# Second layernorm's statistics in the attention loop, two MLP output banks, and the third gelu block's low part on GpSimd, in a Swin block kernel

## The chip, the cores and the metric

The kernel runs on one core of one Trainium2 chip. The metric is the device time of one execution in microseconds (us), median of three runs. A profiled execution has its own time and its own span (from the first to the last instruction); the stretches below are counted from the start of that span. The engines are TensorE (PE, with PEld for its weight loads), VectorE (DVE), ScalarE (ACT), GpSimd (POOL) and SyncE (SP). A name with a q (ACTq, PEq) is the engine's sequencer.

## What is computed

One Swin transformer block on x of shape (16, 56, 56, 48), with shifted windows of 7x7 tokens, 6 heads of 8 channels and a hidden layer of 192:

```python
xs = roll(layernorm(x) * g1 + b1, (-3, -3))       # then cut into windows of 49 tokens
q, k, v = split(xs @ qkv_w + qkv_b)
attn = softmax(q * scale @ k.T + rpb + mask)
x1 = x + roll_back((attn @ v) @ proj_w + proj_b)
h = gelu((layernorm(x1) * g2 + b2) @ fc1_w + fc1_b)   # exact gelu
out = x1 + h @ fc2_w + fc2_b
```

## The kernel before

The 1024 windows are cut into 64 units of 16 windows (784 tokens). A unit's tokens lie as 7 groups of 112 (so a tile of a unit is 112 partitions by 7 by 48). Values that enter a matmul are split in a high and a low 16-bit part, and the products of both are summed; such a low part is made by one engine subtracting the high part from the value.

The kernel has two phases, each a block in which every engine runs its own list of instructions; semaphores alone order the engines among each other, and between the phases all engines meet.

**Attention phase** (`attention_phase`, L300). Every engine's `step(t, ...)` works on several units at once: first layernorm of unit t+2 and t+3, projections of t+1, scores of t, softmax and product with v of t-1 and t-2, output projection of t-3. The residual x1 stays in SBUF (`xres`, one slot per unit). Places that matter here:
- POOL (L386 to L417): eight low parts of the probabilities (`pl`, L389), the centring (`xc`, L207), the reciprocal root of the variance as a power (`rstd`, L232), the scaling (`xn`, L237), then the low part of the attention output (`otok`, L415), which waits for ACT's high part (L507).
- ACT: the exponentials (`p`, L456), the high parts (`KM`, L431, `OT`, L468, `xtok`, L243 and others).
- DVE: the row maxima (L777), the low parts (`KA`, `QAB`, `xtok` L247), the normalization (`on`, L793), the masked copies `QAg` (L771), the residual (`xres`, L846) from the output projection in one PSUM bank (`lin`), 48 columns a group.

**MLP phase** (`mlp_phase`, L920). Again one step a unit; units 3 to 56 run in a hardware loop of two steps an iteration, the others are written out. In step t:
- ACT: high part of the normalized tokens of unit t+2 (`htok` or, for every other unit, `xtok`, L977), then the gelu of the three hidden blocks of unit t (`gel`, L967: 448, 336 and 448 columns), the square of the centred unit t+4 (`sq`, L213) ahead of the third one, then the DMA that transposes the tokens of t+2 (L989). Ahead of the third gelu it waits for DVE's low part of the tokens (`s_xlo`).
- DVE: low part of gelu block 0 (`gl`, L1049), low part of the tokens of t+2 (L1057), low part of block 1, sum and mean of unit t+5 (L193, L197), low part of block 2, sum of squares and variance of t+4 (L218, L222), then the output of unit t-1 (`ybuf`, L1074) from PSUM bank 6.
- POOL: centring of t+4 (L207), `rstd` and scaling of t+3 (L232, L237).
- PE: the two hidden layers' products of unit t (L1003 to L1009, 8 matmuls), then those of the output of unit t-1 (L1016 to L1026, 44 matmuls into bank 6), which wait for the low parts and for DVE to have read bank 6.

So the second layernorm's statistics are made in the MLP phase, from `xres`.

Of the kernel before, what the change touches and what calls it, by code (L numbers as in the profile page):

```python
# [12 lines left out]
EPS = 1e-5  # L13
# [6 lines left out]
CH = 7  # L20
# [36 lines left out]
GW = HTOK + FULL - PT  # L57

# [27 lines left out]
def swin_block_kernel(nc, x, weights, gains, shifts, w2, b2, rpb, headrow_d, grow_d, maskt, ident, onescol, out):  # L86
# [3 lines left out]
    with ctx:  # L90
# [9 lines left out]
        nmean = sb("nmean", [PT, CH], f32)  # L100
# [10 lines left out]
        wh = sb("wh", [HL, WCOLS], f16)  # L111
        wl = sb("wl", [HL, WCOLS], f16)
# [62 lines left out]
        s_OT = sem("OT_ready")  # L175
        s_pads = sem("mlp_pads_ready")
# [3 lines left out]
        s_gl = sem("gelu_low_ready")  # L180
        s_y = sem("y_full")
# [8 lines left out]

        def ln_sum(dve, u, n):
# [3 lines left out]
        def ln_mean(dve, n):  # L195
            dve.wait_ge(s_sum, n)
            nc.vector.tensor_scalar(nmean[:, :], ssum[:, :], -1.0 / C, None, ALU.mult).then_inc(s_mean, 1)  # L197

        def ln_mean_scalar(act, n):
            wait(act, s_xc, n - 1)  # L200
            act.wait_ge(s_sum, n)
            nc.scalar.activation(nmean[:, :], ssum[:, :], ACT.Copy, scale=-1.0 / C).then_inc(s_mean, 1)

        def ln_centre(pool, u, par, n):
            wait(pool, s_xn, n - 2)
            pool.wait_ge(s_mean, n)
            nc.gpsimd.tensor_tensor(xc[par][:, :, :], x_of(u), nmean[:, :].unsqueeze(2).to_broadcast([PT, CH, C]),  # L207
                                    ALU.add).then_inc(s_xc, 1)
# [10 lines left out]

        def ln_variance(dve, n):  # L220
            dve.wait_ge(s_sqsum, n)
            nc.vector.tensor_scalar(var[:, :], sqsum[:, :], 1.0 / C, EPS, ALU.mult, ALU.add).then_inc(s_var, 1)  # L222
# [44 lines left out]
        w2f = sba("w2f", [128, 3, C], f32)  # L267

# [26 lines left out]
        OT = sba("OT", [HL, TOK + FULL - PT], f16)  # L295

# [3 lines left out]
        def attention_phase(e, step, weights, tables):  # L300
# [20 lines left out]
            for t in range(UNITS - 4, UNITS + 3):  # L321
                step(t, t % 2, True)
# [52 lines left out]
        def _(pool):  # L375
# [10 lines left out]
            def step(t, par, late):  # L386
# [37 lines left out]
        def _(act):  # L424
            def step(t, par, late):
# [40 lines left out]
                if exists(t - 3):  # L466
# [17 lines left out]
                if exists(t + 3):  # L484
                    ln_mean_scalar(act, t + 4)
# [33 lines left out]
        def _(pe):  # L519
# [6 lines left out]
            def step(t, par, late):  # L526
# [39 lines left out]
                def out_piece():  # L566
# [146 lines left out]
        def _(dve):  # L713
# [26 lines left out]
            def step(t, par, late):  # L740
# [75 lines left out]
                if exists(t):  # L816
                    rmax(4)
                if exists(t - 2):
# [24 lines left out]
                if exists(t - 3):  # L843
                    dve.wait_ge(s_out, done(t - 3))
                    y = lin[0:PT, 0:CH * C].rearrange("p (c n) -> p c n", n=C)
                    nc.vector.scalar_tensor_tensor(x_of(t - 3), y, 1.0 / (SO * SWT), x_of(t - 3),  # L846
# [3 lines left out]
            def prepare_weights():  # L850
# [17 lines left out]
                for g in range(G):  # L868
# [6 lines left out]
                link(nc.vector.scalar_tensor_tensor(wl[:, WF1:WCOLS], w32[:, WF1:WCOLS], SWT, wh[:, WF1:WCOLS],  # L875
                                                    ALU.mult, ALU.subtract))
# [32 lines left out]
        ybuf = [sb(f"ybuf{i}", [PT, CH * C], f32) for i in range(2)]  # L909

# [9 lines left out]
        def mlp_phase(e, step):  # L920


            for t in range(-5, 3):
# [23 lines left out]
        def _(pool):  # L947
            def step(t, par):
                n = t + 5 + UNITS
# [9 lines left out]
        def _(act):  # L959
            def step(t, par):  # L960
# [9 lines left out]
                n = t + 5 + UNITS  # L970
                if isinstance(t, int) and t == 0:
                    act.wait_ge(s_pads, 2)
                if exists(t + 2):
                    act.wait_ge(s_xn, n - 2)
                    if exists(t):
                        act.wait_ge(s_hT[par], hT_landed(t, par))  # L976
                    nc.scalar.activation(htok[par][:, :, 0:C], xn[:, :, :], ACT.Copy, scale=SX).then_inc(s_xhi, 1)  # L977
# [4 lines left out]
                if exists(t + 4):  # L982
                    ln_square(act, par, n)
                if exists(t + 2):
                    act.wait_ge(s_xlo, n - 2)
                if exists(t):
                    gelu(2)
                if exists(t + 2):
                    act.dma_start_transpose(hT[par][:, :, :], htok[par][:, :, :].rearrange("p c n -> p (c n)"))\  # L989
                      .then_inc(s_hT[par], 16)  # L990
            mlp_phase(act, step)
# [3 lines left out]
        def _(pe):  # L995
            def step(t, par):
# [15 lines left out]
                if exists(t - 1):  # L1012
                    pe.wait_ge(s_gl, 3 * t)
                    wait(pe, s_yo, t - 1)
                    y = banks[6][:, 0:CH * C]
# [4 lines left out]
                    for c in range(CH):  # L1020
                        k, at = c // 4, (c % 4) * PT
                        dst = banks[6][:, c * C:(c + 1) * C]
# [10 lines left out]
        def _(dve):  # L1033
            nc.vector.memset(htok[1][:, :, 2 * C:HL], SX)
# [10 lines left out]
            def step(t, par):  # L1045
# [6 lines left out]
                n = t + 5 + UNITS  # L1052
                if exists(t):
                    split(0)
                if exists(t + 2):
                    dve.wait_ge(s_xhi, n - 2)
                    nc.vector.scalar_tensor_tensor(htok[par][:, :, C:2 * C], xn[:, :, :], SX, htok[par][:, :, 0:C],  # L1057
                                                   ALU.mult, ALU.subtract).then_inc(s_xlo, 1)
# [130 lines left out]
```

## Time and profile before

| | |
|---|---|
| median of three runs | 1101.79 us (1100.09 to 1103.23) |
| profiled execution: its time, its span | 1103.58 us, 1101.80 us |
| attention phase, to the last residual | 0 to 833.3 us, one unit each 12.1 us in the loop |
| MLP phase | from 833.3 us, first gelu at 853.8 us, one unit each 3.84 us in the loop |
| busy in the MLP loop, of 100 us (900 to 1000) | DVE 94.8, POOL 84.3, PE 78.3, ACT 56.6 |
| busy in the attention loop, of 180 us (600 to 780) | PE 171.9, DVE 153.8, ACT 147.9, POOL 137.5 |

Busy time says how much of a stretch an engine worked, not whether the others waited for it. In a timeline each row has start, duration, engine, line and what is written from what; "x2" merges two instructions; the bracket tells how long the engine had been idle and which instruction ended its wait. Instructions of one engine overlap a little: the next may start up to 0.1 us before the one ahead ends.

### The profile page before, as it was taken

Reading aid. Unit: us, or ns where it says so; the run is one execution under the profiler, and the core shown is the slowest. Engines: PE = TensorE matmul, PEld = TensorE weight load, DVE = VectorE, ACT = ScalarE, POOL = GpSimd, SP = SyncE. Lnnn points to the kernel's source line nnn. Section 1 sums busy time; section 2 is a strip of 40 time slices with the busy share of each in tenths; the row PEclk is TensorE's granted clock in tenths of the full one; section 3 lists DMA queues with packets and bytes.
Section 4 is the critical chain, followed back from the end, with each engine's and each line's share of the span. In section 5 each row is a group of like instructions: output and inputs, shape, how many; then the busy total and the mean of one; then the engine's idle time right before and its main releaser. Section 6 shows DMA issues by size and latency. Waiting matters only on the chain. (4 is left out here: it accounts for less than half of the span.)

```text
span 1101.8 us, 45568 instructions
## 1 busy us (share of the span) xinstructions
PE 948.9 (86%) x16004; PEld 753.7 (68%) x16004; DVE 915.0 (83%) x2136; ACT 775.7 (70%) x1730; POOL 810.7 (74%) x971
## 2 busy tenths in 40 slices
PE   0489999999999999999999999999992877777777
PEld 0267878887888778788878887887871445554444
DVE  5678888888888888888888888888855999999997
ACT  0468887887788788878878887887852555555554
POOL 6257777777777777777777777777764888888884
PEclk9989999999999999999999999999995799999999
DMA  1022222222222222222222222222210333334333
GB/s 53 28 70 69 69 75 70 62 73 72 66 64 75 72 61 69 74 68 61 73 72 66 65 75 72 61 76 75 55 45 15 80 89 91 93 90 94 91 89 87
DMA packets 139237, 77.32 MB, mean 70 GB/s; under 512 B 105923, under 2 KB 138980, under 8 KB 139190
## 3 DMA queue, kind: packets, MB, share of 16 engines
q1 hardware_dynamic: 86966, 63.83, 21.9%
q10 hardware_dynamic: 52224, 12.85, 6.1%
q8 instruction: 30, 0.49, 0.2%
q14 instruction: 17, 0.14, 0.0%
HBM read 10.48 MB, written 9.63 MB: 18 GB/s over the span
## 5 line engine op out<-in xcount | busy, mean ns | idle before, releaser
L389 POOL TENSOR_TENSOR pl<-p 113x294 f16<-113x294 f32 x512 | 348.3, 692 | 47.1 <-ACT p L456 35.6
L232 POOL TENSOR_TENSOR rstd<-var,mhalf 112x7 f32<-112x7 f32 x128 | 193.1, 1509 | 94.6 <-ACT var L227 81.9
L456 ACT ACTIVATE p<-banks 113x294 f32<-113x294 f32 x512 | 214.8, 419 | 51.3 <-PE banks L631 41.0
L615 PE MATMUL banks<-Qh,KAg 128*128 128x147 f16 x2048 | 218.4, 228 | 0.0
L777 DVE TENSOR_REDUCE rowmax<-banks 113x12 f32<-113x588 f32 x256 | 192.6, 752 | 10.2 <-PE banks L598 8.7
L615 PEld LDWEIGHTS banks<-Qh,KAg 128*128 128x128 f16 x2048 | 167.1, 97 | 31.1
L631 PE MATMUL banks<-Vb,p 113*128 113x36 f16 x3072 | 175.5, 180 | 0.5 <-POOL pl L389 0.5
L584 PE MATMUL banks<-bs_h,idt 113*128 113x294 f16 x512 | 146.1, 293 | 30.8 <-DVE QAg L771 25.1
L631 PE MATMUL banks<-Vb,pl 113*128 113x36 f16 x1536 | 162.8, 180 | 0.0
L631 PEld LDWEIGHTS banks<-Vb,p 113*128 113x128 bf16 x3072 | 156.5, 97 | 0.7 <-POOL pl L389 0.7
L584 PE MATMUL banks<-bt_h,idt 113*128 113x294 f16 x512 | 148.5, 290 | 3.8 <-DMA Qh<-mT 3.8
L598 PE MATMUL banks<-KAh,QAg 128*128 128x147 f16 x1024 | 148.2, 230 | 0.0
L584 PE MATMUL banks<-bt_l,idt 113*128 113x294 f16 x512 | 147.8, 289 | 0.0
L415 POOL TENSOR_TENSOR otok<-on,otok 113x384 f16<-113x384 f32 x64 | 59.4, 929 | 94.2 <-ACT otok L507 94.2
L207 POOL TENSOR_TENSOR xc<-xres,nmean 112x336 f32<-112x336 f32 x128 | 105.0, 820 | 29.8 <-DVE nmean L197 25.8
L631 PEld LDWEIGHTS banks<-Vb,pl 113*128 113x128 f16 x1536 | 125.2, 96 | 0.0
L967 ACT ACTIVATE gel<-banks 128x448 f32<-128x448 f32 (+1 forms) x192 | 90.5, 505 | 41.8 <-DVE xtok L1057 24.3
L598 PEld LDWEIGHTS banks<-KAh,QAg 128*128 128x128 f16 x1024 | 100.9, 98 | 25.8 <-issue 0.4
L1049 DVE TENSOR_TENSOR gl<-gel 128x448 f16<-128x448 f32 (+1 forms) x192 | 111.6, 583 | 7.1 <-ACT gel L967 7.0
L237 POOL TENSOR_TENSOR xn<-xc,rstd 112x336 f32<-112x336 f32 x128 | 102.2, 799 | 10.9 <-DVE xtok L1057 1.3
L531 PE MATMUL banks<-xT,wh 97*128 97x392 f16 x256 | 88.0, 344 | 11.6 <-DVE KA L750 7.1
L793 DVE TENSOR_TENSOR on<-banks,rsum 49x192 f32<-49x192 f32 x256 | 90.1, 352 | 4.1
(126 smaller groups left out, 2587.8 us busy)
## 6 DMA issues: line engine op xcount, KB each, us to landing
Qh<-QAB SPq DMA_DIRECT2D x192, 98.0 KB, 2.2
Vb<-Vn SPq DMA_DIRECT2D x256, 54.0 KB, 2.1
xres<-in_x SPq DMA_DIRECT2D x64, 147.0 KB, 2.2
KAh<-KA SPq DMA_DIRECT2D x192, 49.0 KB, 1.9
out_y<-ybuf SPq DMA_DIRECT2D x64, 147.0 KB, 2.0
Qh<-mT SPq DMA_DIRECT2D x128, 4.6 KB, 2.2
hT<-xtok ACTq DMA_TRANSPOSE x32, 2.8
hT<-htok ACTq DMA_TRANSPOSE x32, 2.8
```

Source lines behind the costliest of these rows:

```text
L207: nc.gpsimd.tensor_tensor(xc[par][:, :, :], x_of(u), nmean[:, :].unsqueeze(2).to_broadcast([PT, CH, C]), ALU.add).then_inc(s_xc, 1)
L232: nc.gpsimd.tensor_tensor(rstd[:, :], var[:, :], mhalf[:, :], ALU.pow).then_inc(s_pow, 1)
L237: nc.gpsimd.tensor_tensor(xn[:, :, :], xc[par][:, :, :], rstd[:, :].unsqueeze(2).to_broadcast([PT, CH, C]), ALU.mult).then_inc(s_xn, 1)
L389: nc.gpsimd.tensor_tensor(pl[p % 4][:, :, :, 0:N].rearrange("p a w n -> p (a w) n"), p32[p % 4][:, :, :, 0:N].rearrange("p a w n -> p (a w ...
L456: nc.scalar.activation(p32[p % 4][:, :, :, 0:N].rearrange("p a w n -> p w a n"), src, ACT.Exp, scale=1.0 / SB).then_inc(s_exp, 1)
L584: nc.tensor.matmul(bank[:, 0:2 * COLS].rearrange("p (w n) -> p w n", w=2), idt[0:AP_, :], src, start=start, stop=False, skip_group_check=True)
L598: i = nc.tensor.matmul(bank[:, w * COLS:(w + 1) * COLS], QAg[upar][:, 2 * p + w, :, :].rearrange("p g n -> p (g n)"), KAh[upar][:, :, 2 * ...
L615: i = nc.tensor.matmul(bank[:, w * COLS:(w + 1) * COLS], KAg[upar][:, 2 * p + w, :, :].rearrange("p g n -> p (g n)"), Qh[upar][:, level, : ...
L631: i = nc.tensor.matmul(dst, pr[:, hp, :, :].rearrange("p w n -> p (w n)"), v, start=(k == 0), stop=(k == 2))
L777: nc.vector.tensor_reduce(rowmax[:, 2 * p:2 * p + 4, :].rearrange("p (k w) a -> p k (w a)", k=2), sc[0:AP_, :, 0:2 * COLS].rearrange("p k ...
L967: nc.scalar.activation(gel[par][:, k, 0:cols], hb[:, 0:cols], ACT.Gelu, scale=1.0 / (SX * SWT)).then_inc(s_g, 1)
L1049: nc.vector.tensor_tensor(gl[par][:, k, 0:cols], gel[par][:, k, 0:cols], g_high(par)[:, k, 0:cols], ALU.subtract).then_inc(s_gl, 1)
```

## The change

Attention phase. The output projection gets a 49th column, the row sum of `proj_w`, so that PSUM also has the sum of each token's projected values. DVE makes the second layernorm's mean from it and the first one's mean (`nmean2`, 7 values a partition) ahead of the residual. POOL centres the residual of unit t-4 (`xc2`) ahead of `otok`, ACT squares that of t-5 (`sq2`) after `OT`, and DVE sums the squares (`sqsum2`) ahead of the first normalization. Two more steps are written out at the phase's end, and DVE's preparation of the weights gets three small instructions.

MLP phase. Ahead of it variance, deviation (by ACT's square root) and reciprocal deviation with one Newton step are made for all units at once, in two parts. In the steps the sum, mean, square, sum of squares, variance and power are gone. POOL keeps the centring and the scaling, with `xn` as two buffers `mxn`, and gets the low part of the third gelu block, which DVE loses. PE's output products go to bank 6 and 7 in turn, so PE waits for DVE's reading of the unit two back.

The diff, cut:

```diff
+                if exists(t - 4):
+                    pool.wait_ge(s_xres, done(t - 4))
+                    wait(pool, s_sq2, done(t - 5))
+                    nc.gpsimd.tensor_tensor(xc2[:, :, :], x_of(t - 4), spread(of_unit(nmean2, t - 4)), ALU.add).then_inc(s_xc2, 1)
                 if exists(t - 2):
                     pool.wait_ge(s_ohi, done(t - 2))
...
+                if exists(t - 5):
+                    act.wait_ge(s_xc2, done(t - 5))
+                    wait(act, s_sqsum2, done(t - 6))
+                    nc.scalar.activation(sq2[:, :, :], xc2[:, :, :], ACT.Square).then_inc(s_sq2, 1)
                 if exists(t - 2):
                     exp(t - 2, 6)
...
-                        dst = lin[:, c * C:(c + 1) * C]
-                        nc.tensor.matmul(dst, tok, wh[:, WP:WP + C], start=True, stop=False)
-                        i = nc.tensor.matmul(dst, tok, wl[:, WP:WP + C], start=False, stop=True)
+                        dst = lin[:, c * YW:(c + 1) * YW]
+                        nc.tensor.matmul(dst, tok, wh[:, WP:WP + YW], start=True, stop=False)
+                        i = nc.tensor.matmul(dst, tok, wl[:, WP:WP + YW], start=False, stop=True)
...
+                if exists(t - 5):
+                    dve.wait_ge(s_sq2, done(t - 5))
+                    nc.vector.tensor_reduce(of_unit(sqsum2, t - 5), sq2[:, :, :], AX.X, ALU.add).then_inc(s_sqsum2, 1)
                 if exists(t - 2):
                     wait(dve, s_olo, done(t - 3))
                     normalize(0)
...
+                    nc.vector.scalar_tensor_tensor(of_unit(nmean2, t - 3), y[:, :, C], -1.0 / (SO * SWT * C), of_unit(nmean, t - 3),
+                                                   ALU.mult, ALU.add)
...
+                link(nc.vector.tensor_reduce(wpsum[:, :], w32[:, WP:WP + C], AX.X, ALU.add))
+                link(nc.vector.tensor_scalar(wh[:, WPS:WPS + 1], wpsum[:, :], SWT, None, ALU.mult))
+                link(nc.vector.scalar_tensor_tensor(wl[:, WPS:WPS + 1], wpsum[:, :], SWT, wh[:, WPS:WPS + 1],
+                                                    ALU.mult, ALU.subtract))
...
                 if exists(t + 4):
-                    ln_centre(pool, t + 4, par, n)
+                    u = t + 4
+                    wait(pool, s_mxn, done(u - 2))
+                    nc.gpsimd.tensor_tensor(xc[par][:, :, :], x_of(u), spread(of_unit(nmean2, u)), ALU.add).then_inc(s_mxc, 1)
                 if exists(t + 3):
-                    ln_rsqrt(pool, n - 1)
-                    ln_scale(pool, 1 - par, n - 1)
...
+                    pool.wait_ge(s_mxc, done(u))
+                    wait(pool, s_mlo, done(u - 2))
+                    nc.gpsimd.tensor_tensor(mxn[1 - par][:, :, :], xc[1 - par][:, :, :], spread(of_unit(refined2, u)),
+                                            ALU.mult).then_inc(s_mxn, 1)
+                if exists(t):
+                    pool.wait_ge(s_g, 3 * t + 3)
+                    nc.gpsimd.tensor_tensor(gl[par][:, 2, 0:HTOK], gel[par][:, 2, 0:HTOK], g_high(par)[:, 2, 0:HTOK],
+                                            ALU.subtract).then_inc(s_gl2, 1)
...
-                if exists(t + 4):
-                    ln_square(act, par, n)
                 if exists(t + 2):
-                    act.wait_ge(s_xlo, n - 2)
+                    act.wait_ge(s_mlo, done(t + 2))
...
-                    pe.wait_ge(s_gl, 3 * t)
-                    wait(pe, s_yo, t - 1)
-                    y = banks[6][:, 0:CH * C]
+                    pe.wait_ge(s_gl, 2 * t)
+                    pe.wait_ge(s_gl2, t)
+                    wait(pe, s_yo, t - 2)
+                    y = banks[7 - par][:, 0:CH * C]
...
-                if exists(t + 5):
-                    dve.wait_ge(s_xc, n)
-                    ln_sum(dve, t + 5, n + 1)
-                    ln_mean(dve, n + 1)
-                if exists(t):
-                    split(2)
-                if exists(t + 4):
-                    ln_sum_squares(dve, n)
-                    dve.wait_ge(s_pow, n)
-                    ln_variance(dve, n)
```

How the MLP loop then stands on POOL: one step of the loop before (the first of an iteration), then the same step of the change. `xc` is the centring, `xn` and `mxn` the scaling, `gl` the low part of a gelu block; the brackets name the semaphores waited for.

```order
L206 REGISTER_ALU [waits normalized]
L207 ISA [waits mean_ready]
L207 TENSOR_TENSOR xc<-xres,nmean 112x336
L231 REGISTER_ALU [waits normalized]
L232 TENSOR_TENSOR rstd<-var,mhalf 112x7 [waits variance_ready]
L237 TENSOR_TENSOR xn<-xc,rstd 112x336 [waits rstd_ready,x_low_ready]
```

```order
L993 ISA [waits mlp_normalized]
L993 REGISTER_ALU
L993 TENSOR_TENSOR xc<-xres,nmean 112x336
L1002 REGISTER_ALU [waits mlp_x_low_ready,mlp_centred,residual_rstd_ready]
L1002 TENSOR_TENSOR mxn<-xc,refined 112x336 [waits mlp_x_low_ready,mlp_centred]
L1005 ISA
L1006 TENSOR_TENSOR gl<-gel 128x448 [waits gelu_ready]
```

A short instruction on 7 columns went from each step, and a long one on 448 columns came, behind a wait for the third gelu of the same unit.

The same for DVE, from the loop's start: before, then now (`ssum`, `nmean`, `sqsum` and `var` are the statistics).

```order
L1049 TENSOR_TENSOR gl<-gel 128x448 [waits gelu_ready]
L1056 REGISTER_ALU
L1057 SCALAR_TENSOR_TENSOR htok<-xn,htok 112x7x48 [waits x_high_ready]
L1047 REGISTER_ALU
L1049 TENSOR_TENSOR gl<-gel 128x336 [waits gelu_ready]
L1062 REGISTER_ALU
L193 ISA [waits mean_ready,centred]
L193 TENSOR_REDUCE ssum<-xres 112x7
L196 REGISTER_ALU
L197 TENSOR_SCALAR nmean<-ssum 112x7 [waits sums_ready]
```

```order
L1121 TENSOR_TENSOR gl<-gel 128x448 [waits gelu_ready]
L1127 REGISTER_ALU
L1128 SCALAR_TENSOR_TENSOR htok<-mxn,htok 112x7x48 [waits mlp_x_high_ready]
L1119 REGISTER_ALU
L1121 TENSOR_TENSOR gl<-gel 128x336 [waits gelu_ready]
L76 ISA [waits y_full]
L1135 ISA [waits stored0]
L1135 SCALAR_TENSOR_TENSOR ybuf<-banks,xres 112x336
```

The order of block 0's low part, the tokens' low part and block 1's low part is as it was; the output's reading now follows at once.

## Rows read from the trace of the kernel before

**Rows 1.** ACT's timeline in the MLP loop: start us, us, engine, line, what; idle before.

```profile
959.49 0.55 ACT L967 ACTIVATE gel<-banks 128x448 f32<-128x448 f32 x1 [0.49 <-DVE htok L1057]
...
960.87 0.48 ACT L977 ACTIVATE xtok<-xn 112x336 f16<-112x336 f32 x1 [0.84 <-POOL xn L237]
961.26 0.87 ACT L967 ACTIVATE gel<-banks 128x448 f32<-128x448 f32 x2
...
963.30 0.55 ACT L967 ACTIVATE gel<-banks 128x448 f32<-128x448 f32 x1 [0.80 <-DVE xtok L1057]
...
965.07 0.48 ACT L977 ACTIVATE htok<-xn 112x336 f16<-112x336 f32 x1 [1.22 <-POOL xn L237]
965.46 0.87 ACT L967 ACTIVATE gel<-banks 128x448 f32<-128x448 f32 x2
...
967.17 0.55 ACT L967 ACTIVATE gel<-banks 128x448 f32<-128x448 f32 x1 [0.47 <-DVE htok L1057]
```

**Rows 2.** DVE's timeline in the same stretch.

```profile
962.16 0.61 DVE L1049 TENSOR_TENSOR gl<-gel 128x448 f16<-128x448 f32 x1
...
966.02 0.63 DVE L1049 TENSOR_TENSOR gl<-gel 128x448 f16<-128x448 f32 x1
966.56 0.50 DVE L1057 SCALAR_TENSOR_TENSOR htok<-xn,htok 112x336 f16<-112x336 f32 x1
```

**Rows 3.** Timeline of all engines in the attention loop, 400 to 408 us.

```profile
401.89 0.42 ACT L456 ACTIVATE p<-banks 113x294 f32<-113x294 f32 x1
...
402.39 0.68 POOL L389 TENSOR_TENSOR pl<-p 113x294 f16<-113x294 f32 x1 [0.40 <-ACT p L456]
...
403.02 0.75 POOL L207 TENSOR_TENSOR xc<-xres,nmean 112x336 f32<-112x336 f32 x1
...
403.55 0.58 DVE L247 SCALAR_TENSOR_TENSOR xtok<-xn,xtok 112x336 f16<-112x336 f32 x1 [0.57 <-ACT xtok L243]
...
403.91 1.49 POOL L389 TENSOR_TENSOR pl<-p 113x294 f16<-113x294 f32 x2
```

**Rows 4.** The same view in the MLP loop, 943.9 to 944.3 us.

```profile
943.92 0.50 DVE L1049 TENSOR_TENSOR gl<-gel 128x336 f16<-128x336 f32 x1
...
944.12 0.91 POOL L237 TENSOR_TENSOR xn<-xc,rstd 112x336 f32<-112x336 f32 x1
```

**Rows 5.** The same view near the end of the MLP phase.

```profile
1076.96 2.18 POOL L232 TENSOR_TENSOR rstd<-var,mhalf 112x7 f32<-112x7 f32 x1 [0.23 <-DVE var L222]
1077.18 0.61 DVE L1049 TENSOR_TENSOR gl<-gel 128x448 f16<-128x448 f32 x1
...
1077.71 0.51 DVE L1057 SCALAR_TENSOR_TENSOR xtok<-xn,xtok 112x336 f16<-112x336 f32 x1
```

**Rows 6.** Groups of POOL, 200 to 600 us: count, busy us, mean ns, idle before.

```profile
L232 POOL TENSOR_TENSOR rstd<-var,mhalf 112x7 f32<-112x7 f32 x33 | 49.2, 1491 | 31.2 <-ACT var L227 31.2
L415 POOL TENSOR_TENSOR otok<-on,otok 113x384 f16<-113x384 f32 x33 | 30.7, 929 | 49.3 <-ACT otok L507 49.3
```

**Rows 7.** Waits, 200 to 600 us: total us, times, longest us.

```profile
DVE mT L800 <- PE banks L641: 24.8, 33, 0.8
...
DVE xtok L247 <- ACT xtok L243: 19.2, 33, 0.6
...
ACT KM L431 <- PE banks L532: 10.4, 33, 0.4
```

**Rows 8.** ACT's timeline in the attention loop.

```profile
407.10 0.47 ACT L213 ACTIVATE sq<-xc 112x336 f32<-112x336 f32 x1
407.47 0.41 ACT L456 ACTIVATE p<-banks 113x294 f32<-113x294 f32 x1
```

**Rows 9.** DVE's timeline in the preparation of the weights.

```profile
24.12 0.20 DVE L877 TENSOR_REDUCE lorow<-idt 128x1 f32<-128x48 f16 x1
```

**Rows 10.** DVE's timeline between the two phases.

```profile
832.80 0.51 DVE L846 SCALAR_TENSOR_TENSOR xres<-banks,xres 112x336 f32<-112x336 f32 x1 [3.70 <-PE banks L575]
```

**Rows 11.** ACT's timeline ahead of the first gelu.

```profile
853.79 0.89 ACT L967 ACTIVATE gel<-banks 128x448 f32<-128x448 f32 x2
```

More of the change, by code:

```diff
@@ L57 @@
 GW = HTOK + FULL - PT
+WPS = WCOLS
+YW = C + 1
+EARLY = 8
 def exists(u):
@@ L175, in swin_block_kernel @@
         s_OT = sem("OT_ready")
+        s_xc2 = sem("residual_centred")
+        s_sq2 = sem("residual_squared")
+        s_sqsum2 = sem("residual_sums_of_squares_ready")
+        s_var2 = sem("residual_variance_ready")
+        s_std2 = sem("residual_deviation_ready")
+        s_newton = sem("refinement_chain")
+        s_rstd2 = sem("residual_rstd_ready")
+        s_mxc = sem("mlp_centred")
+        s_mxn = sem("mlp_normalized")
+        s_mhi = sem("mlp_x_high_ready")
+        s_mlo = sem("mlp_x_low_ready")
         s_pads = sem("mlp_pads_ready")
@@ L188, in x_of, with of_unit, spread @@
             return xres[:, bass.ds(u, 1), :].rearrange("p u (c n) -> p (u c) n", n=C)
+        def of_unit(table, u):
+            return table[:, bass.ds(u, 1), :].rearrange("p u c -> p (u c)")
+        def spread(column):
+            return column.unsqueeze(2).to_broadcast([PT, CH, C])
         def ln_sum(dve, u, n):
@@ L193, in ln_sum, with ln_mean_scalar @@
             nc.vector.tensor_reduce(ssum[:, :], x_of(u), AX.X, ALU.add).then_inc(s_sum, 1)
[L195 to L200, printed above, removed]
+        def ln_mean_scalar(act, u, n):
             act.wait_ge(s_sum, n)
-            nc.scalar.activation(nmean[:, :], ssum[:, :], ACT.Copy, scale=-1.0 / C).then_inc(s_mean, 1)
+            nc.scalar.activation(of_unit(nmean, u), ssum[:, :], ACT.Copy, scale=-1.0 / C).then_inc(s_mean, 1)
         def ln_centre(pool, u, par, n):
@@ L295, in swin_block_kernel @@
         OT = sba("OT", [HL, TOK + FULL - PT], f16)
+        xc2 = sba("xc2", [PT, CH, C], f32)
+        sq2 = sba("sq2", [PT, CH, C], f32)
         def p_high(p):
@@ L320, in attention_phase @@
                 step(i + 1, 1, True)
-            for t in range(UNITS - 4, UNITS + 3):
+            for t in range(UNITS - 4, UNITS + 5):
                 step(t, t % 2, True)
@@ L909, in swin_block_kernel @@
         ybuf = [sb(f"ybuf{i}", [PT, CH * C], f32) for i in range(2)]
+        mxn = [sb(f"mxn{i}", [PT, CH, C], f32) for i in range(2)]
+        var2 = sb("var2", [PT, UNITS, CH], f32)
+        std2 = sb("std2", [PT, UNITS, CH], f32)
+        rstd2 = sb("rstd2", [PT, UNITS, CH], f32)
+        square2 = sb("square2", [PT, UNITS, CH], f32)
+        refined2 = sb("refined2", [PT, UNITS, CH], f32)
+        parts = (slice(0, EARLY), slice(EARLY, UNITS))
         def g_high(par):
@@ L920, in mlp_phase @@
         def mlp_phase(e, step):
-            for t in range(-5, 3):
+            for t in range(-4, 3):
                 step(t, t % 2)
@@ L990, in step @@
                       .then_inc(s_hT[par], 16)
+            for k, part in enumerate(parts):
+                act.wait_ge(s_var2, k + 1)
+                nc.scalar.activation(std2[:, part, :], var2[:, part, :], ACT.Sqrt).then_inc(s_std2, 1)
             mlp_phase(act, step)
@@ L1033, in _, with link @@
         def _(dve):
+            chain = [0]
+            def link(i):
+                chain[0] += 1
+                i.then_inc(s_newton, 1)
+                dve.wait_ge(s_newton, chain[0])
+            for part in parts:
+                nc.vector.tensor_scalar(var2[:, part, :], sqsum2[:, part, :], 1.0 / C, EPS, ALU.mult, ALU.add).then_inc(s_var2, 1)
+            for k, part in enumerate(parts):
+                dve.wait_ge(s_std2, k + 1)
+                link(nc.vector.reciprocal(rstd2[:, part, :], std2[:, part, :]))
+                link(nc.vector.tensor_tensor(square2[:, part, :], rstd2[:, part, :], rstd2[:, part, :], ALU.mult))
+                link(nc.vector.scalar_tensor_tensor(square2[:, part, :], square2[:, part, :], -0.5, var2[:, part, :],
+                                                    ALU.mult, ALU.mult))
+                nc.vector.scalar_tensor_tensor(refined2[:, part, :], square2[:, part, :], 1.5, rstd2[:, part, :],
+                                               ALU.add, ALU.mult).then_inc(s_rstd2, 1)
             nc.vector.memset(htok[1][:, :, 2 * C:HL], SX)
```

43 lines of the change are left out of this document (23 added, 20 removed).

## The prediction, made before any run of the change

> **What bounds the kernel now.** I read the busy time by stage first, then per stage the timeline of each engine and the waits. The attention loop takes 12.1 us a unit with PE busy nearly all the time; the MLP loop takes 3.84 us a unit, and there DVE is busy for 95%. That looks as if taking work from DVE must shorten the MLP loop by as much as is taken. The timeline says otherwise.
>
> Follow ACT through one iteration (two units) of the MLP loop [rows 1]. The third gelu starts at 959.49, 963.30 and 967.17: 7.68 us for two units. Behind it ACT issues a DMA and writes the next tokens' high part (960.87, 965.07), then starts the first gelu 0.39 later (961.26, 965.46). The first gelu's end lets DVE make its low part (966.02), behind which, in DVE's list, stands the tokens' low part (966.56); only that one's end, 967.06, lets ACT start the third gelu, 0.11 later [rows 1, 2]. This ring closes on itself: third gelu, DMA, high part, first gelu, two DVE instructions, third gelu. In the step that begins at 963.30 nothing in it waited for anything else, and it took 3.87 us. In the step that begins at 959.49 the first gelu starts 1.77 after the third; by the 0.56 that DVE needs in the other step it could begin block 0 at 2.33, but begins at 962.16, that is 2.67: DVE was late by 0.34 with other work. So DVE's load costs 0.34 us in every second step and no more. The change leaves every link of the ring where it is. Without DVE's lateness an iteration takes 3.87 + 3.47 = 7.34 us instead of 7.68: 0.17 us a unit is all that the removed DVE work can give.
>
> **What the added POOL work meets.** Some instructions of DVE and POOL keep each other out. In the attention loop DVE's `xtok` (both inputs in SBUF) starts at 403.55 while POOL's centring runs to 403.77; it ends at 404.13, 0.36 after POOL's end, and takes 0.58 instead of the 0.50 of [rows 2]. POOL's next instruction in turn is stretched: two `pl` take 1.49 where one takes 0.68 [rows 3]. In the MLP loop a scaling starts at 944.12 during DVE's `gl`, ends 0.61 after that one's end (944.42) and takes 0.91, not the 0.75 of a free centring [rows 3, 4]. So each has about 0.14 of start, which may overlap, and then a part that is exclusive: 0.36 for the tokens' low part, 0.62 - 0.14 = 0.48 for `gl` of 448 columns, 0.61 for centring and scaling. Today POOL's long instruction in the MLP loop is the power: 1.49 us on 7 columns [rows 6], a time in which block 0 and the tokens' low part run unstretched [rows 2]. The change takes that quiet time away and gives POOL a third long tensor instruction a step.
>
> **The MLP loop, worked out.** Time 0 is the third gelu's start.
> - It ends at 0.55; POOL follows ACT by 0.08 (402.31 to 402.39 [rows 3]), so `gl` of block 2 starts at 0.63. Its price: `pl` is the same operation on 294 columns, 0.68, so 0.14 + 0.54 x 448 / 294 = 0.96. It ends at 1.59.
> - Centring and scaling wait for nothing that is late. Neighbours overlap by 0.05 (403.07 against 403.02 [rows 3]): 1.54 to 2.29 and 2.24 to 2.99.
> - Step of the kind of 963.30: DVE wants block 0 at 2.72 and finds the scaling at work. It gets through from 2.99 to 3.47, the tokens' low part ends 0.41 later as in [rows 2] (3.88), and the third gelu starts at 3.99.
> - Step of the kind of 959.49: DVE wants block 0 at 2.33, POOL the scaling at 2.24. Who wins? Near the end of the phase the power started at 1076.96, 0.22 ahead of DVE's `gl`, and still took 2.18 instead of 1.49; it was let in only at that one's end, although the tokens' low part stood ready at 1077.71 [rows 5]. So an instruction of POOL that starts little ahead loses, and one that waits is let in between two of DVE. Block 0 runs from 2.33 to 2.95, the scaling to 3.56, the tokens' low part to 3.92, the third gelu starts at 4.03.
>
> An iteration takes 3.99 + 4.03 = 8.02 us, 0.34 more than now: 0.17 us a unit. POOL's centring and scaling stand in steps up to t = 60, and the first steps start cold, so I count 58 units: +9.9 us. The Trainium skill, SBUF — State Buffer, section "Who interferes with whom", says that a DVE instruction with two SBUF inputs contends with a GpSimd instruction that reads SBUF, and that whoever issues first keeps the shared port pair for the whole instruction. By its order of issue the scaling would win in both steps and an iteration would take 7.98 us, 1.2 us less over the loop; [rows 5] show the later one winning, and I keep 8.02.
>
> PE's second bank: its products of unit t-1 need block 2's low part at 1.59, take 1.4 us, and DVE reads them after block 1, near 4.3; PE then has a full step in hand. The wait that goes cost nothing on the ring, so I price this edit at 0. If the ring were shorter than PE's work (78.3 us busy for 26 units, 3.0 each), PE would be next.
>
> **The attention loop.** POOL's extra centring, 0.75 [rows 3], stands ahead of `otok`, before which POOL idles 49.3 / 33 = 1.5 us a unit [rows 6]: hidden. DVE's sum of squares, 0.50, stands ahead of the point where DVE waits 0.58 a unit for ACT's `xtok`; the mean of 7 columns, some 0.2, stands ahead of the wait of 0.75 for PE [rows 7]: hidden, with little left. ACT's square costs 0.37 from its start to the next instruction's [rows 8] and stands ahead of a wait of 10.4 / 33 = 0.32 for PE [rows 7], measured after an overlap of 0.1: hidden, with 0.05 to spare. The 49th column changes one column in 48. I take 0 a unit; at best 0 (there is no gain in added work), at worst the 0.37 all on the path, 58 x 0.37 = 21 us. Between them I stay near 0 and let the range have 0.06 a unit, 3.5 us. If the cover of DVE's sum went, the wait for `xtok` would be the place.
>
> **The ends.** Preparation: three small DVE instructions in a chain, 0.20 each [rows 9] and a little between: +0.7. Between the phases the last residual now needs centring, square and sum (0.75 + 0.47 + 0.50 with gaps, 2.0), and eight instructions and a table load stand ahead of DVE's clearing of buffers; in return the 20.5 us from the last residual's end to the first gelu (833.31 to 853.79 [rows 10, 11]) lose three rounds with a power of 1.49. I take 0 for the two together; the square root and the reciprocal on 392 columns have no row here, so -2 to +2.
>
> **Sum.** 9.9 + 0.7 = +10.6 us on an execution of 1103.58 (span 1101.80). The median of the runs, 1101.79, is 1.8 lower; against it the change gives 1112.4.
>
> **Rivals.**
> - DVE keeps its turn: the tokens' low part follows block 0 at once, ahead of the waiting scaling. Then the step of 959.49 takes 2.95 + 0.41 + 0.11 = 3.47, an iteration 7.46, and the time is 1101.79 - 6.4 + 0.7 = 1096.1, faster. For it: the two stand back to back in DVE's list. Against: in [rows 5] the waiting power went in between. Chance 0.13.
> - POOL and DVE hinder each other too little to reach the ring: 7.34 an iteration, 1101.79 - 9.9 + 0.7 = 1092.6. It decides if `gl` on POOL takes under 0.7 us or the scaling has ended by 2.7. Against: [rows 3, 4]. Chance 0.10.
> - The ring opens and PE sets the pace, 3.0 us a unit: some 50 us less, 1050. Against: the ring of [rows 1, 2]. Chance 0.03.
> - The attention loop pays as well: ACT's square shifts the whole of ACT's run up to `xtok`, which DVE waits for. From 0.32 on every further 0.1 costs 5.8 us; with 0.37 uncovered 1134. Chance 0.08.
> - My forecast, 0.60 for 1110 to 1121; the rest lies in mixtures.
>
> **How the numbers follow.** About 0.3% (3.3 us) is what a measurement can tell from no change. Faster are the first three rivals, 0.26 together; same, 0.09, takes mixtures around 1102; slower, 0.65, the forecast and the attention rival. The range reaches down to the second rival, 1092. Up it takes `gl` at the slower rate of `otok` (0.79 for 384 columns instead of 0.54 for 294 [rows 6], +0.10 in one of two steps, +2.9), the 3.5 of attention and the 2 of the ends: 1121.
>
> **What would show it.** Right: third gelus 3.9 to 4.1 us apart; POOL's `gl` near 0.96; DVE's block 0 or tokens' low part stretched by 0.3 to 0.7; POOL's three instructions close together; attention still 12.1 us a unit. Wrong: block 0 and the tokens' low part at 0.62 and 0.50 as now, third gelus under 3.75 us apart, or a longer unit in the attention loop, with a wait of PE for `QAg` that grows.

## Result: 1.0% slower, and the profile after

The changed kernel takes 1112.29 us in the median of four runs (1112.06 to 1114.09), the kernel before in the same session 1101.67 (1100.09 to 1103.23): ratio 1.0104, 95% interval 1.0086 to 1.0121. The forecast was 1112.4.

| profiled execution | before | after |
|---|---|---|
| its time, its span | 1103.58, 1101.80 us | 1112.38, 1110.60 us |
| start of the first, the last residual | 91.7, 832.8 us | 92.5, 833.9 us |
| start of the first, the last gelu | 853.8, 1094.9 us | 856.2, 1104.3 us |
| a unit in the MLP loop | 3.84 us | 3.98 us |

Of the 8.8 us between the spans, 7.0 lie between the first and the last gelu, 0.8 ahead of the first residual, 0.3 in the attention loop, 1.3 between the phases, and the tail gives 0.6 back.

ACT's timeline in the MLP loop of the changed kernel, which answers to [rows 1]:

```profile
961.20 0.54 ACT L1020 ACTIVATE gel<-banks 128x448 f32<-128x448 f32 x1 [1.29 <-DVE xtok L1128]
...
962.95 0.48 ACT L1029 ACTIVATE htok<-mxn 112x336 f16<-112x336 f32 x1 [1.20 <-issue]
963.34 0.86 ACT L1020 ACTIVATE gel<-banks 128x448 f32<-128x448 f32 x2
965.19 0.54 ACT L1020 ACTIVATE gel<-banks 128x448 f32<-128x448 f32 x1 [0.98 <-DVE htok L1128]
...
966.63 0.48 ACT L1029 ACTIVATE xtok<-mxn 112x336 f16<-112x336 f32 x1 [0.90 <-issue]
967.02 0.53 ACT L1020 ACTIVATE gel<-banks 128x448 f32<-128x448 f32 x1
```

The ring stands as before. The high part (962.95, 966.63) comes 1.75 and 1.44 us after the third gelu (961.20, 965.19), where [rows 1] have 1.77 and 1.38, and the first gelu 0.39 after that. What grew most is the time from the first gelu to the third one behind it (third gelus 961.20, 965.19 and 969.16): 1.85 (963.34 to 965.19) instead of 1.71, and 2.14 (967.02 to 969.16) instead of 2.04. The idle time in the brackets ahead of the third gelu grew by more, from 0.47 and 0.80 to 0.98 and 1.29, because the square that stood there is gone. DVE in the same steps, to be held against [rows 2]:

```profile
963.90 0.76 DVE L1121 TENSOR_TENSOR gl<-gel 128x448 f16<-128x448 f32 x1 [1.97 <-ACT gel L1020]
964.58 0.50 DVE L1128 SCALAR_TENSOR_TENSOR htok<-mxn,htok 112x336 f16<-112x336 f32 x1
...
967.57 1.06 DVE L1121 TENSOR_TENSOR gl<-gel 128x448 f16<-128x448 f32 x1 [1.66 <-ACT gel L1020]
968.56 0.49 DVE L1128 SCALAR_TENSOR_TENSOR xtok<-mxn,xtok 112x336 f16<-112x336 f32 x1
```
And POOL, whose third row in each step (`mxn`) is the scaling:

```profile
961.83 0.93 POOL L1006 TENSOR_TENSOR gl<-gel 128x448 f16<-128x448 f32 x1 [1.63 <-ACT gel L1020]
962.72 0.75 POOL L993 TENSOR_TENSOR xc<-xres,nmean 112x336 f32 x1
963.42 0.76 POOL L1002 TENSOR_TENSOR mxn<-xc,refined 112x336 f32<-112x336 f32 x1
965.81 0.93 POOL L1006 TENSOR_TENSOR gl<-gel 128x448 f16<-128x448 f32 x1 [1.63 <-ACT gel L1020]
966.70 0.75 POOL L993 TENSOR_TENSOR xc<-xres,nmean 112x336 f32 x1
967.40 0.75 POOL L1002 TENSOR_TENSOR mxn<-xc,refined 112x336 f32<-112x336 f32 x1
```

Block 0's low part takes 0.76 and 1.06 instead of 0.62; both times it ends 0.48 after the scaling (963.42 + 0.76 = 964.18, 967.40 + 0.75 = 968.15). The tokens' low part is untouched (0.50, 0.49). The busy time of 100 us of this loop, from the windows view (PE, PEld, DVE, ACT, POOL, granted clock, DMA share, GB/s):

```profile
900.00:1000.00 100.00, 78.26 (x1334) 49.12 (x1330) 54.56 (x101) 45.48 (x102) 59.21 (x76) 1.00 0.41 89
```

DVE is busy for 54.6 us instead of 94.8 and POOL for 59.2 instead of 84.3, PE as long as before in the same 100 us, and the loop is slower: a free engine is no shorter ring.

The waits of the attention loop between 200 and 600 us (engine and line, what ended the wait, total, count, longest), which answer to [rows 7] and to the idle time in [rows 6]:

```profile
POOL otok L436 <- ACT otok L532: 26.0, 33, 0.8
...
DVE mT L825 <- PE banks L666: 22.9, 33, 0.8
...
DVE xtok L261 <- ACT xtok L257: 3.1, 16, 0.2
```

DVE's wait for `xtok` fell from 19.2 us to 3.1, POOL's ahead of `otok` from 49.3 to 26.0, and ACT's 10.4 for PE ahead of `KM` has left the list. The added work went into these waits, and 33 units still take the 400 us.

### The profile page after: what moved, and what is told of

Its sections match the earlier page's. It is cut to its first block and busy times, and to the rows that moved or that the text cites. A ratio compares the mean times of both kernels' runs of the same rounds, so it can differ in the third digit from the quotient of the medians.

```text
span 1110.6 us, 45540 instructions
## 1 busy us (share of the span) xinstructions
PE 957.4 (86%) x16004; PEld 756.7 (68%) x16004; DVE 858.2 (77%) x1957; ACT 772.5 (70%) x1733; POOL 797.7 (72%) x1035
## 5 line engine op out<-in xcount | busy, mean ns | idle before, releaser
L1121 DVE TENSOR_TENSOR gl<-gel 128x448 f16<-128x448 f32 (+1 forms) x128 | 89.5, 701 | 112.5 <-ACT gel L1020 112.5
L246 POOL TENSOR_TENSOR rstd<-var,mhalf 112x7 f32<-112x7 f32 x64 | 95.3, 1489 | 83.4 <-ACT var L241 83.4
L1006 POOL TENSOR_TENSOR gl<-gel 128x448 f16<-128x448 f32 x64 | 59.7, 933 | 107.9 <-ACT gel L1020 107.9
L775 DVE SCALAR_TENSOR_TENSOR KA<-banks,KM 128x392 f16<-128x392 f32 x128 | 72.4, 566 | 20.2 <-ACT KM L452 16.7
```

Source lines behind the costliest of these rows:

```text
L246: nc.gpsimd.tensor_tensor(rstd[:, :], var[:, :], mhalf[:, :], ALU.pow).then_inc(s_pow, 1)
L1121: nc.vector.tensor_tensor(gl[par][:, k, 0:cols], gel[par][:, k, 0:cols], g_high(par)[:, k, 0:cols], ALU.subtract).then_inc(s_gl, 1)
```

## Experiments

Two theories stood against each other after this. Both take the ring for granted and differ in what holds it up. **The scaling**: POOL's third low part pushes centring and scaling to the moment of DVE's block 0, which must wait for the scaling's end. **Lateness behind the ring**: the third block's low part is later on POOL than on DVE, so PE's products, the bank or the transposing DMA set the pace.

### 1. The third block's low part back on DVE

```diff
 (DVE)   split(1)
+        split(2)
 (POOL)  centre, scale
-        gl of block 2
 (PE)    waits for DVE's three low parts instead of two and POOL's one
```

> The changed kernel with the third block's low part back on DVE, after block 1's; GpSimd keeps centring and scaling only; statistics in the attention loop and two y banks stay. Theory (a ring of ACT and DVE, held up by GpSimd's scaling only because the low part on GpSimd pushes it to the moment of DVE's block 0): the ring runs free at 7.34 us an iteration, 3.67 a unit, third gelus 3.6 to 3.7 apart, block 0 at 0.62 unstretched; 1101.7 + 1.8 (start and ends, as measured in the changed kernel) - 58 x 0.17 = 1093.6, range 1090 to 1097. Rival 1 (DVE's load is the limit again, now it has the low part back): no faster than the kernel before plus the ends, 1102 to 1104. Rival 2 (DVE's lateness was most of the 3.84 and the ring is looser than I think): PE sets the pace at 3.0 to 3.3 a unit, 1055 to 1072.

Measured: 1095.11 us against 1102.03, ratio 0.9939 (0.9923 to 0.9956). DVE:

```profile
962.02 0.63 DVE L1116 TENSOR_TENSOR gl<-gel 128x448 f16<-128x448 f32 x1 [0.88 <-ACT gel L1016]
962.57 0.50 DVE L1123 SCALAR_TENSOR_TENSOR htok<-mxn,htok 112x336 f16<-112x336 f32 x1
...
963.76 0.82 DVE L1116 TENSOR_TENSOR gl<-gel 128x448 f16<-128x448 f32 x1 [0.27 <-ACT gel L1016]
...
965.57 0.63 DVE L1116 TENSOR_TENSOR gl<-gel 128x448 f16<-128x448 f32 x1 [0.57 <-ACT gel L1016]
```

Block 0 is at its 0.63 again. The third gelus are 3.85 and 3.54 apart, 7.39 an iteration against 7.34 expected. So statistics and banks together, without the low part on GpSimd, make the kernel 0.6% faster, by 0.14 us a unit (7.68 to 7.39 an iteration) of the 0.17 that the prediction gave to DVE's lateness, and the low part on GpSimd turns this into a loss.

### 2. The scaling later, nothing moved between engines

```diff
-                    wait(pool, s_mlo, done(u - 2))
+                    wait(pool, s_mlo, done(u - 1))
```

> The changed kernel, where GpSimd's scaling waits for the tokens' low part of one unit later (count u instead of u - 1). No work moves to another engine. Theory: now the scaling runs beside the third gelu and block 1's low part, off the ring; then the third block's low part from about 0.9 to 1.85 and the centring to about 2.55 after the third gelu's start. Block 0 of DVE, wanted at 2.33 and 2.72, meets 0.2 us of centring in one step and none in the other: an iteration takes 7.4 to 7.6 us and the time is 1094 to 1102. Rival (the late low part of block 2 itself is the cost, by way of PE's products and the y bank): that low part comes 0.3 us later than in the changed kernel, so 1112 or more, up to 1130. Rival (transposing DMA, now 3.6 us to landing, sets the pace): no change, 1112.

Measured: 1096.18, ratio 0.9938 (0.9920 to 0.9957). POOL:

```profile
962.51 0.78 POOL L1002 TENSOR_TENSOR mxn<-xc,refined 112x336 f32<-112x336 f32 x1 [1.17 <-DVE xtok L1128]
963.25 0.93 POOL L1006 TENSOR_TENSOR gl<-gel 128x448 f16<-128x448 f32 x1
964.14 0.75 POOL L993 TENSOR_TENSOR xc<-xres,nmean 112x336 f32 x1
966.38 0.75 POOL L1002 TENSOR_TENSOR mxn<-xc,refined 112x336 f32<-112x336 f32 x1 [1.50 <-DVE htok L1128]
```

DVE's block 0 in this stretch:

```profile
965.06 0.62 DVE L1121 TENSOR_TENSOR gl<-gel 128x448 f16<-128x448 f32 x1 [1.97 <-ACT gel L1020]
```

The third gelus stand at 962.37 and 966.22. The scaling now starts 0.14 after one, the low part of block 2 ends 1.81 after it instead of 1.56, and the kernel is 16 us faster than the changed one. One wait settles it between the theories: the low part came later and the time fell. Block 0 took 0.63 and 0.62, and an iteration 7.39.

### 3. The second product's bank taken back

```diff
-                    wait(pe, s_yo, t - 2)
-                    y = banks[7 - par][:, 0:CH * C]
+                    wait(pe, s_yo, t - 1)
+                    y = banks[7][:, 0:CH * C]
...
```

> The changed kernel with one bank for the second product, as before the change. Theory: the bank is worth nothing while the ring sets the pace, since DVE reads the products near 4.3 us after the third gelu and the next ones start at 5.5: 1112, within 3 us. Rival (the second bank pays for part of the change): 1116 or more.

Measured: 1112.13, ratio 1.0094 (1.0077 to 1.0111): the changed kernel's 1112.29 within 0.2. The bank is worth nothing on this ring.

### 4. Half of the third low part

```diff
-  gl[par][:, 2, 0:HTOK], gel[par][:, 2, 0:HTOK], ...
+  gl[par][:, 2, 0:2 * PT], gel[par][:, 2, 0:2 * PT], ...
```

> The changed kernel, where GpSimd makes only the first half (224 of 448 columns) of the third block's low part; the other half of it is left out. Theory: that instruction is 0.39 us shorter, the scaling ends 0.39 earlier after the third gelu, 2.58 instead of 2.97. In the step where DVE wants block 0 at 2.70 it waits no more; in the one where it wants it at 2.38 it still waits, to 2.58. An iteration takes 7.96 - 0.39 x 2 + 0.1 (the part of the first that was not waited for) = 7.3 to 7.6: 1092 to 1102. Rival (the hindrance goes by how much GpSimd reads, not by when its scaling ends): a sixth less of GpSimd's work and less than a third of the loss, 1108 to 1111.

Measured: 1095.48, ratio 0.9933 (0.9911 to 0.9956). The scaling and, beside it, block 0 in the step whose third gelu stands at 965.63:

```profile
967.47 0.75 POOL L1002 TENSOR_TENSOR mxn<-xc,refined 112x336 f32<-112x336 f32 x1
968.02 0.69 DVE L1121 TENSOR_TENSOR gl<-gel 128x448 f16<-128x448 f32 x1 [1.66 <-ACT gel L1020]
```

The low part took 0.56 instead of 0.93, the scaling ends 2.59 after the third gelu instead of 2.98, block 0 took 0.69 and, in the other step, 0.63, and the third gelus came 3.60 and 3.86 apart, 7.46. A sixth less of POOL's work took away the whole loss: with experiment 2, where POOL does all of its work, this shows that what counts is when the scaling ends.

### 5. The scaling pushed behind block 0

```diff
             gl of block 2 on POOL
+                    wait(pool, s_spare, done(t - 1))
+                    nc.gpsimd.tensor_tensor(spare[:, :, :], x_of(t)[:, 0:2, :], x_of(t)[:, 0:2, :], ALU.add).then_inc(s_spare, 1)
```

> The changed kernel with one more GpSimd instruction of about 0.3 us in each step, behind the low part (a sum of 96 columns of the residual into a tile that nobody reads). Centring then runs from 1.80 to 2.55 after the third gelu and scaling is issued near 2.50, 0.12 after DVE's block 0 in the step where that is wanted at 2.38, and 0.2 ahead of it in the other (2.70). Two theories of who gets in. First come: in the first step block 0 goes in at the centring's end, ahead of the scaling, and the tokens' low part with it; third gelu at 3.55 instead of 3.97, the other step 4.25 or less: 7.5 to 8.0 an iteration, 1097 to 1113, although GpSimd does more. GpSimd keeps it (its next instruction overlaps the end of the one before, as DVE's do): block 0 waits for the scaling's end, 3.25, in both steps, 8.4 to 8.6 an iteration, 1124 to 1131.

Measured: 1125.11, ratio 1.0203 (1.0181 to 1.0225). DVE in the step whose third gelu stands at 962.86, block 0 and the tokens' low part:

```profile
965.25 0.66 DVE L1125 TENSOR_TENSOR gl<-gel 128x448 f16<-128x448 f32 x1 [1.60 <-ACT gel L1024]
965.83 1.05 DVE L1132 SCALAR_TENSOR_TENSOR xtok<-mxn,xtok 112x336 f16<-112x336 f32 x1
```
POOL there, centring and scaling:

```profile
964.68 0.75 POOL L995 TENSOR_TENSOR xc<-xres,nmean 112x336 f32 x1
965.38 1.14 POOL L1004 TENSOR_TENSOR mxn<-xc,refined 112x336 f32<-112x336 f32 x1
```

The time is that of "GpSimd keeps it", the rows are not. Block 0 was issued at 965.25, 0.13 ahead of the scaling, and went in first, at the centring's end (965.43), taking 0.66. The scaling (965.38) went in at its end, 965.91, and took 1.14; the tokens' low part (965.83) came last and took 1.05. In this step the three went by their order of issue. My first-come number was wrong because it let the tokens' low part follow block 0. In the other step the scaling was ahead and block 0 took 1.07. The third gelus are 4.29 and 4.14 apart.

### 6. The ring opened: the tokens' low part first

```diff
 (DVE)
+        tokens' low part (t + 2)
         split(0)
-        tokens' low part (t + 2)
         split(1)
```

> The changed kernel, where DVE makes the tokens' low part ahead of block 0's low part. Theory: the ring loses the first gelu and block 0 as links (high part, tokens' low part, third gelu remain, and ACT's own list of high part and three gelus, about 1.4 + 1.4 to 1.8 us). Then PE (3.0 us a unit) or GpSimd (three instructions, 2.4 us plus what it loses to DVE) sets the pace: 3.0 to 3.3 us a unit, third gelus as far apart, time 1054 to 1072. Rival (the pace is set by GpSimd's late low part of block 2, by PE's wait for it, or by the transposing DMA's landing of 3.6 us): DVE's order does not matter, 1108 to 1113. Rival (the scaling keeps DVE out of the tokens' low part instead of block 0, and ACT then waits at the third gelu as long): gain of only 0.5 us a unit, about 1080.

Measured: 1082.52, ratio 0.9809 (0.9784 to 0.9834). The direction was right, the size too large: 30 us less than the changed kernel, where 40 to 58 were expected. ACT, the high part and the three gelus in one row:

```profile
960.79 0.48 ACT L1029 ACTIVATE xtok<-mxn 112x336 f16<-112x336 f32 x1 [1.74 <-POOL mxn L1002]
961.18 1.40 ACT L1020 ACTIVATE gel<-banks 128x448 f32<-128x448 f32 x3
```

POOL, low part, centring and scaling:

```profile
960.63 0.93 POOL L1006 TENSOR_TENSOR gl<-gel 128x448 f16<-128x448 f32 x1
961.52 1.97 POOL L993 TENSOR_TENSOR xc<-xres,nmean 112x336 f32 x1
963.45 0.74 POOL L1002 TENSOR_TENSOR mxn<-xc,refined 112x336 f32<-112x336 f32 x1
```
DVE beside it, the tokens' low part and two low parts in one row:

```profile
961.31 0.61 DVE L1126 SCALAR_TENSOR_TENSOR xtok<-mxn,xtok 112x336 f16<-112x336 f32 x1 [0.67 <-ACT xtok L1029]
961.85 1.03 DVE L1121 TENSOR_TENSOR gl<-gel 128x448 f16<-128x448 f32 x2
```

The ring is open: no gelu waits any more, the three run as one group (1.40). POOL now sets the pace, busy for 100.00 of 100 us: its centring starts at 961.52 and must stand until DVE's tokens' low part and both low parts behind it are through (962.88), 1.97 instead of 0.75. A unit takes 3.53. So POOL's 100 us hold 1.22 us a unit in which it only stands, and it is now the high part that waits, for POOL's scaling. The rival that named 1080 comes close in time, but not by its cause: ACT does not wait at the third gelu.

### 7. The same with the third low part back on DVE

The edits of 1 and 6 together.

> The changed kernel, the tokens' low part ahead of block 0's on DVE, and the third block's low part back on DVE. With the order alone GpSimd was busy without a gap, 3.53 us a unit, of which its centring stood 1.97 us while DVE's three two-input instructions ran. Theory: with the third low part on DVE, GpSimd has two instructions a unit and 0.93 less; PE (85.7 us busy for 28.3 units of the run before, 3.03) or the shared part of DVE and GpSimd (2.9) sets the pace: 3.05 to 3.3 us a unit, 1101.7 + 1.8 - 58 x (0.54 to 0.79) = 1058 to 1072. Rival (DVE is the limit: 2.75 us of its own plus waits for GpSimd's 1.2): 3.5 to 3.95 a unit, 1082 to 1108. Rival (the high part waits for a scaling that comes late, since the scaling waits for the tokens' low part): about 3.5, 1080 to 1085.

Measured: 1056.55, ratio 0.9584 (0.9567 to 0.9600). This is 1.5 us below the expected range and beats both kernels. Its windows:

```profile
900.00:1000.00 100.00, 97.28 (x1699) 61.64 (x1698) 97.29 (x163) 57.41 (x132) 81.23 (x66) 1.00 0.50 115
```

Two units take 6.14 us (third gelus 960.10 and 966.24), 3.07 each. PE is busy for 97.3 of 100 us, DVE as long; POOL's two instructions have room to wait. Which of PE and DVE sets the pace no run separates.

### 8. The fastest version with one bank

The bank edit of 3 on top of 7.

> The fastest version so far (tokens' low part first, third block's low part on DVE, 3.07 us a unit, PE busy 97 of 100 us) with one y bank. Theory (the bank was worth nothing only because the ring left PE a pause): now PE starts a unit's products 0.5 to 1 us before DVE has read those of the unit before and waits for that: 3.3 to 3.9 a unit, 1068 to 1105. Rival (PE can wait without loss, DVE's shared part sets the pace): 1055 to 1060.

Measured: 1059.98, ratio 0.9612 (0.9590 to 0.9634), 3.4 above experiment 7, little more than a measurement can tell. The time is the rival's (1055 to 1060), not the theory's (1068 or more). The wait I expected is there, but small: PE waited 3.4 us, 18 times, for `ybuf`, between 900 and 1010, since DVE reads the products right behind the third low part, for which PE's weight loads wait anyway (8.7 us, 17 times).

### 9. Each half of the idea on the kernel before

Only the third low part moved to POOL, and, apart from it, only DVE's order turned:

```diff
 (kernel before, POOL)        (kernel before, DVE)
   centre, power, scale       + tokens' low part (t + 2)
 + gl of block 2                split(0)
                              - tokens' low part (t + 2)
```

> The kernel before with only the third block's low part moved to GpSimd, at the end of its step; the power, the sums and the one y bank stay as they were. Theory: GpSimd then has centring 0.75, power 1.49, scaling 0.75 and the low part 0.93 in a step, 3.7 us with overlaps, and loses what DVE's two-input instructions take, 0.4 to 1.2 us; besides, its scaling or low part comes at DVE's block 0. 4.1 to 4.9 us a unit, 1117 to 1163, middle 1130. Rival (the move alone frees DVE and the ring loses DVE's lateness of 0.34): 1092 to 1097.

> The kernel before with DVE's tokens' low part ahead of block 0's, nothing else. Theory: the ring opens there too, but DVE's own load (94.8 us busy of 100 at 3.84 us a unit, 3.64) takes its place, with some waiting for GpSimd: 3.64 to 3.8 a unit, 1090 to 1100. Then the statistics' move is worth something only together with this order. Rival (DVE was not near its limit): 3.3 or less, under 1071, and the move of the statistics would be worth nothing. Rival (the single normalized buffer makes a new ring of scaling, high part, low part): 3.84 or more, 1102 or more.

Measured: 1129.59, ratio 1.0242 (1.0223 to 1.0262), and 1141.53, ratio 1.0356 (1.0338 to 1.0373). The first is as expected: POOL and DVE are both busy for 97 of 100 us. The second missed my theory; its last rival, 1102 or more, had the direction, not the size. POOL in this kernel:

```profile
961.52 0.75 POOL L207 TENSOR_TENSOR xc<-xres,nmean 112x336 f32<-112x336 f32 x1 [0.27 <-DVE var L222]
962.23 2.71 POOL L232 TENSOR_TENSOR rstd<-var,mhalf 112x7 f32<-112x7 f32 x1
965.08 0.75 POOL L237 TENSOR_TENSOR xn<-xc,rstd 112x336 f32<-112x336 f32 x1
966.10 0.75 POOL L207 TENSOR_TENSOR xc<-xres,nmean 112x336 f32<-112x336 f32 x1 [0.27 <-POOL xn L237]
966.81 2.71 POOL L232 TENSOR_TENSOR rstd<-var,mhalf 112x7 f32<-112x7 f32 x1
```

With DVE's three two-input instructions in one run (961.90 to 963.59) the power takes 2.71 instead of 1.49, the scaling waits for it, and the high part for the scaling; POOL's three set a pace of 4.58 a unit. The single normalized buffer, that rival's cause, is not what the scaling waits for: it starts 0.14 after the power's end (964.94), while DVE had read the buffer by 962.63. The order that gains 39 us in the kernel without the power (experiment 1 to 7) costs 39 in the kernel with it; the two kernels also differ in the statistics and in a bank, and that the power is the cause is read from these rows.

### 10. Without the statistics in the attention loop

```diff
-  (POOL) xc2 = x + nmean2     (ACT) sq2 = square of xc2     (DVE) sqsum2 = sum of sq2
+  (DVE)  memset(var2, 1.0)    after the loop
```

> The changed kernel without the centring, the square and its sum in the attention loop; a constant takes the variance's place, so the second normalization is left out in part. Theory (these instructions lie under waits): the last residual of the attention loop comes as in the changed kernel (833.9) within 0.7 us, and only the gap between the phases shortens, by 1.5 to 2.5: 1109 to 1112. Rival (they cost 0.06 us a unit or more): 1104 to 1108, with the last residual 3.5 us or more earlier.

This kernel leaves out the true variance of the second layernorm. Measured: 1108.99, ratio 1.0059 (1.0042 to 1.0077). The first residual starts at 93.0 and the last at 834.9: 741.9 us for 63 units, with the statistics 741.4. The last residual comes 1.0 later than in the changed kernel, 0.5 of it from the start, where 0.7 were allowed for; it is not earlier, as the rival had it. From the last residual to the first gelu it takes 20.1 instead of 22.3, and that 2.2 is most of the gain of 3.3.

## Why the prediction was right

**The ring.** Right, and the ground of all the rest: DVE lost 40% of its work and nothing was gained. Freed of hindrance, it took 7.39, 7.39 and 7.46 an iteration (experiments 1, 2, 4) where 7.34 was worked out; turned open, the time fell by 20 and 46 us.

**GpSimd's new price and place.** Low part 0.93 (forecast 0.96), centring from 1.52 (1.54) and scaling from 2.22 to 2.98 (2.24 to 2.99) after the third gelu, all in the step of 961.20. In that step the third gelu came 3.99 later, as forecast.

**Who wins in the other step: wrong.** The prediction, on [rows 5], let block 0 in ahead of the scaling and gave 4.03. The scaling, issued at 967.40, 0.17 ahead of block 0, kept it out until its end; the third gelu came after 3.97, and an iteration took 7.96, not 8.02. By the order of issue the prediction had 7.98. The Trainium skill, SBUF — State Buffer, section "Who interferes with whom", says that issue order decides who blocks, and that DVE instructions with two SBUF inputs contend with GpSimd instructions that read SBUF. For a scaling and block 0 the traces agree on the order, here and in experiment 5; in experiment 6 they do not, since the centring issued at 961.52 stood through low parts of DVE that were issued from 961.85 on. Nor does one keep the other out for a whole instruction: block 0, 0.62 long, ends 0.48 after the scaling. My reading of [rows 5], that a GpSimd instruction with a small lead loses, rested on a power alone and does not carry over to a scaling. The rows had a sign of the difference: while the power ran on, the tokens' low part took its usual 0.51, so a power does not keep DVE out over its length as a scaling does.

**The first rival** (the tokens' low part follows block 0 ahead of the waiting scaling) fell: in the loop of the changed kernel the scaling was never left waiting, and in experiment 5, where it was, it went in between the two.

**58 units x 0.17 = 9.9.** Too large: 3.98 - 3.84 = 0.14 a unit makes 8.1 over 58, and from first to last gelu 7.0 came together; where the remaining 1.1 went, at the phase's two ends, stays open.

**The ends, 0.7 + 0.** Too small by 1.4. The start was close: DVE's next step of the preparation (`lorow`) starts 0.5 later [rows 9], and the first residual 0.8 later. Between the phases it is 1.3 more where I had 0, inside the bounds. The row that was missing, the reciprocal on 392 columns, and the one behind it, in the changed kernel:

```profile
839.72 2.59 DVE L1100 RECIPROCAL rstd<-std 112x392 f32<-112x392 f32 x1
842.34 1.06 DVE L1101 TENSOR_TENSOR square<-rstd 112x392 f32<-112x392 f32 x1
```

These 3.7 us stand ahead of DVE's clearing of the buffers, which starts at 846.1 instead of 835.2, so the rounds with a power that were saved do not pay for them.

**Attention, 0 a unit.** Right: from the first to the last residual it takes 741.1 us before, 741.4 in the changed kernel and 741.9 without the centring, the square and its sum (experiment 10). **The bank, 0.** Right for this ring (experiment 3).

**The sum.** That 1112.4 met 1112.3 is partly luck: on the profiled executions the difference is 8.8, not 10.6, of which I had 9.9 in the loop (it was 7.0) and 0.7 elsewhere (1.8); the kernel before was 1.8 above its median in the execution shown, the changed one 0.1. The sign did not hang on luck, since experiments 2 and 4 remove the loss with the scaling's lateness alone. The chances had a slip: slower, as the forecast (0.60) and the attention rival (0.08) together, is 0.68 and not 0.65.

## What to carry to other kernels

Busy time of an engine tells nothing of a loop that closes on itself: write the ring out link by link, then ask whether a link needs to be in it. Here one instruction's place in DVE's list was worth more than all the work taken off DVE, but only in the kernel whose statistics, and with them the power on GpSimd, had left the loop (experiment 9). When work goes from DVE to GpSimd, ask first at which moment GpSimd's later instructions will then run, and which two-input instruction of DVE stands on the path there.

## What was not expected of the hardware

**Turns.** The waiting side is not always let in next. In experiment 5 the scaling went in after one instruction of DVE; in experiment 6 the centring, issued 0.40 before the end of the tokens' low part, had to let two more low parts go by. Both were issued right behind another POOL instruction that had held DVE up. What decides between these I could not find, and no run was made for it alone.

**The clock.** In experiment 5 the granted clock of the MLP loop fell:

```profile
900.00:1000.00 100.00, 85.76 (x1222) 50.92 (x1221) 57.00 (x95) 42.84 (x96) 68.10 (x96) 0.83 0.39 84
```

Its mean is 0.83, that is the 1.2 GHz level for a third of the time, where the changed kernel above has 1.00, the 2.4 GHz level; PE's work is the same, but a unit takes 4.21 us instead of 3.98. At a granted clock of 1.00, from 900 to 910, PE was busy for 6.6 of 10 us, in the changed kernel for 7.9; in the next 10 us of experiment 5 the clock was 0.83. In the two kernels of experiment 9 it was 0.79 and 0.74, at 4.32 and 4.58 us a unit. In experiment 5 it did not set the time: the first gelu still followed the high part by 0.39, as in [rows 1], and from one high part of `htok` to the next each of the 24 iterations between 875 and 1080 took 8.41 to 8.43 us, at either level.
